# Cross-attention on one core: whole float32 exponentials times values, bias added to x, four output buffers

### What does this kernel compute?

```python
Q = (query @ w_q.T).reshape(B, S, 16, 32).transpose(0, 2, 1, 3)   # B 8, S 1024, model 512
K = (key @ w_k.T).reshape(B, -1, 16, 32).transpose(0, 2, 1, 3)    # 64 keys a batch
V = (value @ w_v.T).reshape(B, -1, 16, 32).transpose(0, 2, 1, 3)
attn = softmax(einsum('bhqd,bhkd->bhqk', Q, K) / sqrt(32))
ctx = einsum('bhqk,bhkd->bhqd', attn, V).transpose(0, 2, 1, 3).reshape(B, S, 512)
x = ctx @ w_o.T + b_o + query
out = (x - mean(x)) * rsqrt(var(x) + 1e-5) * ln_gamma + ln_beta   # all float32
```

### Which lines change?

The exponentials are no longer split: each slot multiplies them in plain float32 by the values and by a block of ones, in eight products of 64 rows by 32 columns. The block matrices of values, their fills and the bias product go. The bias is added to the loaded x by GpSimd, which also computes the shift of the mean. Two copies of the maxima become four. The output has four buffers instead of two, the heads of a pair keep their keys in natural order, and the early slots and the tail are written out in new orders; GpSimd scales all tiles but the last.

```diff
-                    for pair in range(2):
-                        sp.dma_start(max_rows[64 * pair:64 * pair + 8, :].bitcast(fp32).rearrange(
-                            "p (b j) -> p b j", j=32), max_turned[:, :]).then_inc(max_rows_filled, 16)
+                    for pair in range(2):
+                        for part in range(2):
+                            row = 64 * pair + 8 * part
+                            sp.dma_start(max_rows[row:row + 8, :].bitcast(fp32).rearrange("p (b j) -> p b j", j=32),
+                                         max_turned[:, part, :]).then_inc(max_rows_filled, 16)
...
+                    sp.dma_start(out[P * i:P * (i + 1), :], y[:, i % 4, :]).then_inc(y_stored[i % 4], 16)
...
+            def combine_values(n):
+                b, g = n // PER_BATCH, n % G
+                pe.wait_ge(exp_done, n + 1)
+                wait(pe, c_raw_done, n)
...
+                for what in range(2):
+                    for pair in range(2):
+                        for head in range(2):
+                            rows, col = slice(64 * head, 64 * (head + 1)), 64 * (what ^ head) + 32 * pair
+                            mm = nc.tensor.matmul(ps_c[col:col + DK, head, :],
+                                                  ones[rows, :] if what else values[rows, b, g, pair, :],
+                                                  probs[rows, n % 2, pair, :], start=True, stop=True)
+                mm.then_inc(c_product, 1)
...
                 if not second:
...
+                    wait(pe, z_done, i)
                     wait(pe, q_lo_done, n)
...
-                    combine_values(t - 2, False)
                     subtract_max(t - 1)
-                    start_output(i + 1)
-                    combine_values(t - 2, True)
+                    combine_values(t - 2)
...
+            score(SLOTS - 1)
+            project_output(56)
+            combine_values(SLOTS - 3)
+            subtract_max(SLOTS - 2)
+            project_output(57)
+            project_output(58)
+            subtract_max(SLOTS - 1)
+            combine_values(SLOTS - 2)
+            project_output(59)
+            combine_values(SLOTS - 1)
+            for i in (60, 61, 62, 63):
+                project_output(i)
...
+            def exponentiate(n):
+                act.wait_ge(shifted_done, n + 1)
+                wait(act, c_product, n - 1)
+                nc.scalar.activation(probs[:, n % 2, :, :], ps_s[:, 2 * (n % 2):2 * (n % 2) + 2, :], ACT.Exp,
+                                     scale=SCALE).then_inc(exp_done, 1)
...
+            for t in range(OUT_LAG, SLOTS - 1):
+                i = t - OUT_LAG - 1
+                log_sums(t - 3)
+                negate_max(t - 1)
+                invert_sums(t - 3)
+                if i >= 0:
+                    invert_deviation(i)
+                if t + SPLIT_AHEAD < SLOTS:
+                    split_x(t + SPLIT_AHEAD)
+                context_to_hi(t - 3)
+                if i >= 0:
+                    normalise(i)
+                queries_to_hi(t + 1)
+                exponentiate(t - 1)
...
+            for t in range(OUT_LAG, SLOTS - 1):
+                i = t - OUT_LAG
+                turn_max(t - 1)
+                divide(t - 3)
+                turn_scores(t)
+                half_maxima(t)
+                add_residual(i)
+                queries_to_lo(t + 1)
+                fold_halves(t)
+                statistics(i)
...
+            def add_bias(i):
+                pool.wait_ge(x_loaded[i % 2], 16 * (i // 2 + 1))
+                nc.gpsimd.tensor_tensor(x_raw[:, i % 2, :], x_raw[:, i % 2, :], bias_row[:, :], ALU.add
+                                        ).then_inc(x_biased, 1)
...
+            for t in range(OUT_LAG, SLOTS - 1):
+                i = t - OUT_LAG
+                if i >= 1:
+                    shift_mean(i - 1)
+                if t + SPLIT_AHEAD < SLOTS:
+                    split_x(t + SPLIT_AHEAD)
+                context_to_lo(t - 3)
+                if i >= 1:
+                    scale(i - 1)
+                add_bias(i + 1)
```

More of the change, by code:

```diff
@@ L161, in key_blocks @@
         def key_blocks(t, s, j):
[L163 to L169, removed]
+            return t[DK * j:DK * (j + 1), s, :, KEYS * (j % 2):KEYS * (j % 2 + 1)]
         def fill_keys(queue, b, part, j):
@@ L230, in _ @@
                     for head in range(2):
[L231 to L234, removed]
+                        row = 64 * pair + 8 * part + 4 * head + pair
+                        sp.dma_start(select[row:row + 1, KEYS * head:KEYS * (head + 1)].bitcast(fp32),
+                                     signs[0:1, part, :]).then_inc(select_filled, 16)
             for u in range(KT, SPLIT_AHEAD + 3):
@@ L246, in late_loads @@
                 if 1 <= t <= KT:
-                    load(wo_raw, t - 1, woT_v, wo_loaded)
+                    for head in range(2):
+                        sp.dma_start(wo_raw[64 * head:64 * (head + 1), t - 1, :],
+                                     woT_v[t - 1, :, :].rearrange("(p h d) n -> h p d n", p=2, h=2)[head, :, :, :]
+                                     ).then_inc(wo_loaded[t - 1], 16)
                 if t == 5:
+                    sp.dma_start(bias_row[:, :], b_o.partition_broadcast(P)).then_inc(bias_loaded, 16)
+                    for s in range(2):
+                        sp.dma_start(x_raw[:, s, :], x[s * P:(s + 1) * P, :]).then_inc(x_loaded[s], 16)
                     for row, src in ((gamma_row, gamma), (beta_row, beta)):
                         sp.dma_start(row[:, :], src.partition_broadcast(P)).then_inc(gains_loaded, 16)
[L251 to L270, removed]
             for t in range(SLOTS + OUT_LAG + 2):
@@ L284, in _ @@
                     wait(sp, shifted_done, t)
-                    wait(sp, bias_added, t - OUT_LAG + 2)
                     for pair in range(2):
-                        sp.dma_start(max_rows[64 * pair:64 * pair + 8, :].bitcast(fp32).rearrange(
-                            "p (b j) -> p b j", j=32), max_turned[:, :]).then_inc(max_rows_filled, 16)
+                        for part in range(2):
+                            row = 64 * pair + 8 * part
+                            sp.dma_start(max_rows[row:row + 8, :].bitcast(fp32).rearrange("p (b j) -> p b j", j=32),
+                                         max_turned[:, part, :]).then_inc(max_rows_filled, 16)
                 i = t - OUT_LAG - 2
                 if i >= 0:
-                    if i < TILES - LAST:
+                    if i == TILES - 1:
+                        sp.wait_ge(last_y_done, 1)
+                    else:
                         sp.wait_ge(y_done, i + 1)
-                    else:
-                        sp.wait_ge(last_y_done, i - (TILES - LAST) + 1)
-                    sp.dma_start(out[P * i:P * (i + 1), :], y[:, i % 2, :]).then_inc(y_stored[i % 2], 16)
+                    sp.dma_start(out[P * i:P * (i + 1), :], y[:, i % 4, :]).then_inc(y_stored[i % 4], 16)
                 late_loads(t)
-                next_blocks(t)
-            for s in range(2):
-                sp.wait_ge(y_stored[s], 16 * TILES // 2)
+                b, r = t // PER_BATCH + 1, t % PER_BATCH
+                if b < BATCHES and r < 4:
+                    if r == 0:
+                        wait(sp, scores_done, t)
+                    for f in (2 * r, 2 * r + 1):
+                        fill_keys(sp, b, f // 4, f % 4)
+            for s in range(4):
+                sp.wait_ge(y_stored[s], 16 * TILES // 4)
         @block.tensor
@@ L339, in project_queries, with project_values @@
                 mm.then_inc(q_product, 1)
-            def project_values(b2, ks):
-                for k in ks:
+            def project_values(b2):
+                wait(pe, even_values_done, 2 * b2)
+                wait(pe, odd_values_done, 2 * b2)
+                keys = slice(b2 * P, (b2 + 1) * P)
+                for k in range(KT):
                     if b2 == 0:
                         pe.wait_ge(wv_lo_done, k + 1)
-                    elif k == 0:
-                        pe.wait_ge(values_lo_done, b2)
-                        pe.wait_ge(first_vbd_lo_done, 4)
-                    keys = slice(b2 * P, (b2 + 1) * P)
                     mm = three_passes(ps_o[:, 0, :], [((ctx_hi[:, k, keys], ctx_lo[:, k, keys]),
@@ L451, in project_both @@
                                 mm_o.then_inc(o_product, 1)
-            def combine_values(n, second):
-                b, g = n // PER_BATCH, n % G
-                if second:
-                    pe.wait_ge(first_values_done, n + 1)
-                else:
-                    pe.wait_ge(p_hi_done, n + 1)
-                    wait(pe, c_raw_done, n)
-                    if n == 0:
-                        pe.wait_ge(values_zeroed, 10)
-                        pe.wait_ge(first_vbd_hi_done, 4)
-                        pe.wait_ge(first_vbd_lo_done, 4)
-                    elif n % PER_BATCH == 0:
```

(224 more changed lines are left out.)

416 lines of the change are left out of this document (104 added, 312 removed).

### What does the profiler show before the change?

The page is one execution under the profiler, slowest core; times in us unless marked ns, Lnnn a source line. Parts: engine busy times, 40 slices in busy tenths (PEclk is TensorE's granted clock), DMA queues, the critical chain, the costliest instruction groups (busy, mean ns, idle before and its releaser), DMA issues.

```text
span 615.1 us, 12235 instructions
## 1 busy us (share of the span) xinstructions
PE 582.4 (95%) x4330; PEld 462.0 (75%) x4330; DVE 472.7 (77%) x874; ACT 450.3 (73%) x799; POOL 476.6 (77%) x333
## 2 busy tenths in 40 slices
PE   8888889998999999999999999998999999999875
PEld 7655558887877888788868788886888877888553
DVE  7857348876888888888868888886888877888657
ACT  7657467867877788888777888885888777877831
POOL 4627347886988888988878888897789888878840
PEclk9989889998999999999989999998999999999988
DMA  8342213332343333433334233333334423122323
GB/s 308 126 91 58 57 42 96 95 91 92 114 116 87 114 103 104 121 115 91 102 97 120 85 109 113 102 115 88 100 104 118 114 84 93 55 71 74 108 85 120
DMA packets 79757, 62.74 MB, mean 102 GB/s; under 512 B 52272, under 2 KB 52272, under 8 KB 79696
## 3 DMA queue, kind: packets, MB, share of 16 engines
q1 hardware_dynamic: 79696, 61.96, 33.9%
HBM read 39.39 MB, written 16.78 MB: 91 GB/s over the span
## 4 chain that ended last, share of the span: by engine, by line
PE 81%; DVE 6%; ACT 4%; DMA 4%; issue 3%; SPq 1%; POOL 1%; ACTq 0%; DVEq 0%
PE ps_q L425 23%; PE ps_o L431 23%; PE ps_c L473 13%; PE ps_s L368 6%; DMA out<-y 4%; PE ps_o L393 3%; PE ps_o L307 3%; PE ps_s L307 3%; PE ps_s L379 3%; PE ps_q L307 2%; SPq L287 1%; ACT inverse L582 1%; DVE q_lo L634 1%; DVE turned L721 1%; DVE half_max L727 1%
## 5 line engine op out<-in xcount | busy, mean ns | idle before, releaser
L817 POOL TENSOR_TENSOR p_lo<-probs,p_hi 128x1024 fp32r<-128x1024 f32 x59 | 142.2, 2410 | 67.3 <-ACT p_hi L515 67.3
L425 PE MATMUL ps_q<-x_hi,wq_lo 64*128 64x512 f32 x448 | 179.1, 400 | 6.2 <-DVE q_lo L634 6.2
L431 PE MATMUL ps_o<-wo_hi,c_lo 64*128 64x512 f32 x448 | 179.1, 400 | 0.0
L431 PE MATMUL ps_o<-wo_lo,c_hi 64*128 64x512 f32 x448 | 178.2, 398 | 0.0
L425 PE MATMUL ps_q<-x_lo,wq_hi 64*128 64x512 f32 x448 | 177.4, 396 | 0.0
L425 PE MATMUL ps_q<-x_hi,wq_hi 64*128 64x512 f32 x448 | 176.9, 395 | 0.0
L431 PE MATMUL ps_o<-wo_hi,c_hi 64*128 64x512 f32 x448 | 176.8, 395 | 0.0
L425 PEld LDWEIGHTS ps_q<-x_hi,wq_lo 64*128 64x128 f32 x448 | 83.5, 186 | 17.8 <-DVE q_lo L634 10.5
L721 DVE STREAM_TRANSPOSE turned<-ps_s 128x1024 f32<-128x1024 f32 x64 | 80.0, 1251 | 14.1 <-PE ps_s L368 9.8
L431 PEld LDWEIGHTS ps_o<-wo_lo,c_hi 64*128 64x128 f32 x448 | 84.0, 188 | 8.4
L425 PEld LDWEIGHTS ps_q<-x_hi,wq_hi 64*128 64x128 f32 x448 | 83.8, 187 | 8.6
(11 more groups left out here) (123 smaller groups left out, 1436.2 us busy)
## 6 DMA issues: line engine op xcount, KB each, us to landing
xT_raw<-in_xT SPq DMA_DIRECT2D x64, 256.0 KB, 3.0
x_raw<-in_x SPq DMA_DIRECT2D x64, 256.0 KB, 2.9
out<-y SPq DMA_DIRECT2D x64, 256.0 KB, 2.2
max_rows<-max_turned SPq DMA_DIRECT2D x128, 16.0 KB
ctx_raw<-in_ctxT SPq DMA_DIRECT2D x4, 256.0 KB, 5.0
wk_raw<-in_wkT SPq DMA_DIRECT2D x4, 256.0 KB, 5.3
wq_raw<-in_wqT SPq DMA_DIRECT2D x4, 256.0 KB, 6.0
wv_raw<-in_wvT SPq DMA_DIRECT2D x4, 256.0 KB, 7.3
```

Source lines behind the costliest of these rows:

```text
L425: return nc.tensor.matmul(ps_q[:, 0, :], w[l][half, k, dims], x_[r][half, qc % 2, k, :], start=(half is lower and k == 0 and step == 0), s ...
L431: return nc.tensor.matmul(ps_o[:, 0, :], cx[l][half, k, tile], wo[r][half, k, :], start=False, stop=(half is lower and k == KT - 1 and ste ...
L817: nc.gpsimd.tensor_tensor(p_lo[:, :, :], probs_of(n)[:, :, :], p_hi[:, :, :].bitcast(fp32), ALU.subtract).then_inc(p_lo_done, 1)
```

### What were the times without the change?

| | |
|---|---|
| time, median of 3 (lowest, highest) | 613.3 us (612.41, 617.44) |
| profiled execution, its own time | 616.87 us |
| its span | 615.1 us |
| granted TensorE clock | 0.977 |
| PE busy | 582.4 us (95%) |
| PEld busy | 462.0 us (75%) |
| DVE busy | 472.7 us (77%) |
| ACT busy | 450.3 us (73%) |
| POOL busy | 476.6 us (77%) |
| chain that ended last | PE 81%, DVE 6%, ACT 4%, DMA 4%, issue 3% |

### What did the forecast say?

It took TensorE to bound the steady slot, afterwards with VectorE's z and q_lo on its path. From 613 us it subtracted 8 (slots), 5 (buffers) and 4 (early slots and tail), giving 596 us, range 578 to 630.

### Did it help?

Faster: a run takes 4.0% less time than it did.

The changed kernel takes 590.35 us (median of four, 589.02 to 593.05) against 615.24 us for the kernel before on the same chip: a ratio of 0.9603, 95% interval 0.9543 to 0.9664, so 24.9 us faster. The profiled execution took 589.02 us, with a span of 587.2 us and a granted clock of 0.982. The kernel before was run again beside each set of experiments; three of those fourteen executions were in a slower state of the core and are left out, and the rest have medians of 612.55 us (experiments 1, 2, 3 and 5) and 612.24 us (4 and 6). Between sets the same kernel thus differs by up to 3 us, so smaller differences are read from the traces and not from the medians.

What follows compares the result with a forecast made beforehand.

Steps and rivals of the forecast that it cites:

- That TensorE sets the steady slot before and never rests: Steady stage of the kernel before: TensorE is never idle, and one slot lasts 8.30 us.
- That only a small part of the saved TensorE work lies on the path: Steady slot: 1.75 us removed, but z and q_lo leave TensorE idle; 0.15 us saved, times 56 about 8 us.
- What four buffers bring: Output stores: four buffers end ScalarE's store waits, 17.1 us in 200 us, some reaching TensorE; 5 us for the run.
- That the parts could be added up one by one: Whole run: slot, buffers, and early slots with tail as separate savings of 8, 5 and 4 us.
- Start and tail together 4 us: Early slots and tail: fewer value products but two more GpSimd passes per late tile, counted as 4 us gained.
- The passes of GpSimd that the forecast named: Tail: two more GpSimd passes for each late tile, counted within the 4 us gain of early slots and tail.
- The feared side: Steady slot: float32 tiles do not overlap, or four maxima copies land late; 8.8 us, about 640 us; slower chance 0.22.

Runs made afterwards that it cites:

- experiments 1: The kernel before with four output buffers instead of two: 604.44 us against 612.55 us, ratio 0.9862.
- 2: The changed kernel with two output buffers instead of four: 650.45 us against 612.55 us for the kernel before, ratio 1.0628.
- 3: The changed kernel with q_lo made for 256 of 512 rows from the second slot on: 577.89 us, ratio 0.945 to the kernel before.
- 5: The changed kernel with its eight float32 products of each slot issued twice: 620.36 us, ratio 1.0133 to the kernel before.
- 4: The kernel before with four output buffers and q_lo made for 256 of 512 rows from the second slot on: 603.84 us, ratio 0.986.
- 6: The changed kernel without GpSimd's bias pass for the last six tiles: 584.89 us against 612.24 us for the kernel before, ratio 0.9562.

### Why was the prediction right, and where it was off?

The kernel became 24.9 us faster (615.24 to 590.35 us). Two causes of about one size carry most of it. Two more output buffers took away pauses behind late stores: given to the kernel before by themselves they brought it from 612.55 to 604.44 us, and in the profiled executions the pauses come to 13.8 us. And a cheaper filling of TensorE between two slots' projections shortened 55 steady slots from 8.30 to 8.12 us, 9.9 us. A faster start (8.3 us in the profiled runs, of which some 4 us may be scatter) and a slower tail (4.1 us) make up the rest. In the profiled executions the parts add up, 13.8 + 9.9 + 8.3 - 4.1 = 27.9 us, the difference of the spans 615.1 and 587.2 us; of the two profiled executions the first lay above its median and the second below, so the medians are 3 us closer.

- **That TensorE sets the steady slot before and never rests: right for q_lo, not for z.** With the low part of q halved, and four buffers, the kernel before still took 603.8 us against 604.4 us, so shortening q_lo bought nothing. But the product that enters the output bias waited for z: in 23 of some 24 slots TensorE's weight load stood idle for 0.3 us until z was done. What a shorter z would have bought was not measured.
- **That only a small part of the saved TensorE work lies on the path: right, and the step that decided the steady slot.** Six float32r pairs and the bias product, 1.75 us, gave way to eight float32 products, priced at 0.9 us with an allowance of twice that; two rounds of 0.43 us, 0.86 us, as measured with the products issued twice. The forecast held that z and then q_lo on VectorE would now be the longer path, and gave 1.85 us for it and 8.15 us for the slot; the trace has 1.75 us, 0.31 us of it idle, and 8.12 us. The runs bear the mechanism out: a q_lo 0.27 us shorter made the changed kernel's slot 0.21 us shorter (577.9 us), and the eight products issued twice lengthened it by 0.52 us only (620.4 us), for 0.35 us fell into idle time.
- **What four buffers bring: the mechanism right, the term mis-sized.** The forecast counted 5 us; the buffers alone measured 8.1 us in the medians and 13.8 us in the profiled stretch. It took 17.1 us of waits of ScalarE for stores in 200 us as the sign, but not the length of single slots. Most of the waits, about 0.6 us in a slot, hid in slack, but three stores landed late enough to reach TensorE by way of q_hi and q_lo, and a pause cost twice: 1.43 us of idle time in one of them, then 3.4 us at a granted clock of 0.53, with a step of 0.43 us in place of 0.23 us. The step of z, slot by slot, shows such slots at once, 11.5 to 12.0 us among slots of 8.30 us.
- **That the parts could be added up one by one: off, though the sum did not suffer.** With two output buffers the changed kernel takes 650.5 us, slower than the kernel before. ScalarE now writes y before the store that would free one of only two buffers is issued. With two it waits about 2.9 us in nearly every slot, and store, ScalarE's work, the copies of the maxima and the next store form a ring of 9.13 us. The forecast took the buffers for an addition of 5 us; in the changed kernel they are a condition.
- **Start and tail together 4 us: right as a sum, by luck.** Start and tail had opposite signs, -8.3 and +4.1 us, and the first is sure only to some 4 us. The passes of GpSimd that the forecast named do cost: without the bias for the last six tiles the kernel takes 584.9 us, and the tail 49.5 us, as long as before the change. What made the start faster was not taken apart; several things change there at once.
- **The feared side: it did not come.** The float32 tiles overlap, all eight. The four copies of the maxima take 2.65 us of issue and make TensorE wait 1.8 us in 200 us; they are near to mattering, as 8.2 us in the kernel with the shorter q_lo shows.

The Trainium skill bears on the product price in two places. The Trainium skill's "TensorEngine Tiling (Array Packing)", section Tiling Modes, lists eight tiles of 64x32 which work independently, and says that a change of mode drains the engine. The Trainium skill's "FP8 and Floating Point Precision", section TensorE Precision Notes, gives true FP32 four passes. An estimate from these, 4 x 512 columns at 2.4 GHz with all eight tiles at once, is 0.85 us, and the trace has 0.86 us. At both changes of mode the traces have a longer step: from the maximum's pair to the first float32 product it is 0.34 to 0.35 us, where the usual step is 0.23 us, and with the products issued twice it is 0.57 us from the last float32 round to the next projections, where the rounds are 0.43 us apart.

### What carries over to other kernels?

When work is taken from the engine that sets the pace, lay the remaining work of that stretch beside the chain of the other engines that runs through it; the saving ends where the chain is longer. Before pricing a wait by its total, list the steps of one instruction that comes once in a slot: a few long slots can hold more than all the small waits, and each can cost again through the clock, as here. An output buffer stays taken until its store has landed, and here the queue's order let a store go 9.4 us (before) and 12.7 us (after) after its tile was complete. So the order of the engines, the order of a DMA queue and the number of buffers are one decision.

### What was not expected of the hardware?

- Eight float32 products of 64x32 tiles by 512 columns leave two records each, run side by side in two rounds of 0.43 us, and cost 0.86 us together, though one record alone is 0.61 us long.
- In the kernel before, after an idle time of 1.43 us of TensorE the first products already came at the lower clock, with a step of 0.43 us, and it stayed so for more than 3 us. After the longest, of 1.91 us, the first pairs still came 0.23 us apart before the step rose to 0.43 us. Idle times of 0.31 us in every slot did not lower the clock: it is granted at 1.00 from 110 to 550 us in the changed kernel.
- The same two output buffers cost the kernel before some 8 us and the changed kernel 60 us. What differs is when ScalarE writes y: 2.3 us after the issue of the store that frees the buffer or 0.7 us before it, with 2.2 us (median) from issue to landing.
